# Typed edge passes of a graph network kernel: deeper look-ahead for masks, products, picks and type products, and the scan's turn-back moved forward

**Trace summary.** One profiled execution on the slowest core, in us unless ns is written; L12 is line 12 of the kernel. 1 busy time (PEld: TensorE's weight loads), 2 busy tenths in 40 slices (PEclk: granted clock), 3 DMA queues, 4 the chain that ended last, 5 costly groups with the idle time before them and its releaser, 6 DMA issues.

```text
span 10320.9 us, 166744 instructions
## 1 busy us (share of the span) xinstructions
PE 7380.4 (72%) x47814; PEld 5073.0 (49%) x47814; DVE 5668.8 (55%) x10584; ACT 1843.0 (18%) x4749; POOL 5982.8 (58%) x5797
## 2 busy tenths in 40 slices
PE   3888577777777377777776677777776677777775
PEld 3777455555555255555554344444444344444443
DVE  9999655555555544444444455555554455555554
ACT  0767322222222100000000100000001100000000
POOL 1333566666666466666665566666665566666665
PEclk7999788888888699988998788888887788888887
DMA  5100133333333122222222222222222222222222
GB/s 226 70 14 15 47 93 95 93 94 93 95 93 93 47 64 64 65 64 65 66 65 56 87 63 63 63 63 64 63 62 68 78 63 63 63 63 64 63 62 56
DMA packets 696071, 734.83 MB, mean 71 GB/s; under 512 B 344179, under 2 KB 407027, under 8 KB 693108
## 3 DMA queue, kind: packets, MB, share of 16 engines
q1 hardware_dynamic: 396198, 327.23, 10.8%
q0 software_dynamic: 185600, 197.76, 10.7%
q10 hardware_dynamic: 114198, 208.88, 5.3%
HBM read 428.29 MB, written 305.03 MB: 71 GB/s over the span
## 4 chain that ended last, share of the span: by engine, by line
PE 54%; DVE 16%; issue 14%; another core or an unknown queue 11%; DVEq 3%; ACT 2%; POOL 1%; DMA 0%; ACTq 0%; POOLq 0%; SPq 0%
PE ps L1840 34%; PE ps L1861 6%; DVE picked_nodes L1326 4%; PE ps L1888 3%; PE ps L1728 2%; DVE gat L1409 2%; PE ps L1924 2%; PE ps L1695 2%; PE ps L1700 1%; DVE big L1313 1%; PE ps L1914 1%; DVE oh L1107 1%; POOL big L823 1%; DVE shared L1420 1%
## 5 line engine op out<-in xcount | busy, mean ns | idle before, releaser
L813 POOL DMA_INDIRECT gat<-typed_table,idx x2738 | 2714.2, 991 | 1706.6 <-PE ps L1888 663.2
L813 POOL DMA_INDIRECT gat<-node_table,idx x2640 | 2618.1, 992 | 1660.1 <-issue 794.4
L1840 PE MATMUL ps<-big 128*128 128x320 bf16 x14700 | 2600.5, 334 | 341.3 <-issue 184.8
L1840 PEld LDWEIGHTS ps<-big 128*128 128x128 bf16 x14700 | 1571.6, 109 | 1157.5 <-issue 346.0
L1326 DVE SCALAR_TENSOR_TENSOR picked_nodes<-node_ids,nodes_in_groups,ps 128x320 f32<-128x320 f32 x882 | 481.7, 546 | 2891.4 <-remote 1256.0
L1840 PE MATMUL ps<-shared,big 128*128 128x320 bf16 x11760 | 2027.3, 333 | 50.3 <-DVE big L1313 50.3
L1840 PEld LDWEIGHTS ps<-shared,big 128*128 128x128 bf16 x11760 | 1295.0, 110 | 1038.2 <-issue 471.6
L902 ACT COPY dmp<-ps 128x256 f32<-128x256 f32 x1568 | 580.6, 370 | 6045.0 <-PE ps L1924 3145.3
L1888 PE MATMUL ps<-ident,gat 128*128 128x128 f32 x3136 | 712.5, 314 | 1027.2 <-DVE gat L1409 550.6
L1888 PEld LDWEIGHTS ps<-ident,gat 128*128 128x128 f32 x3136 | 409.6, 155 | 1195.6 <-issue 1163.4
L1446 DVE TENSOR_TENSOR_SCAN scn<-flags,scn,ps 128x256 f32<-128x256 bf16 x1176 | 871.2, 741 | 1.2 <-DVE scn L1446 0.6
(11 more groups left out here) (307 smaller groups left out, 7366.7 us busy)
## 6 DMA issues: line engine op xcount, KB each, us to landing
scan_rows<-dmp ACTq DMA_DIRECT2D x784, 256.0 KB
flags<-keep_and_type_rows SPq DMA_DIRECT2D x784, 128.0 KB
spread_table<-tsl SPq DMA_DIRECT2D x101, 576.0 KB
shared<-spread_table SPq DMA_DIRECT2D x196, 288.0 KB
group_rows<-node_group_rows SPq DMA_DIRECT2D x392, 128.0 KB
gat<-typed_table,idx POOLq DMA_INDIRECT x2738
gat<-node_table,idx POOLq DMA_INDIRECT x2640
typed_table<-shared SPq DMA_DIRECT2D x20, 1280.0 KB
```

What stands on the lines that cost most here:

```text
L813: nc.gpsimd.indirect_dma_start(gat[:, k, g // ST, g % ST, :], None, table[:, :], bass.IndirectOffsetOnAxis(ap=idx[:, k, g:g + 1], axis=0)) ...
L1840: last = nc.tensor.matmul(product_bank(q, n), by[:, n % 2, a, :], rows[:, t, a, :, :].rearrange("p d b -> p (d b)"), start=a == 0 and t == ...
```

**Old kernel.**

- runs, median (lowest to highest): 10361.47 us (10352.99 to 10361.53)
- profiled execution, its own time: 10322.73 us
- its span, first to last instruction: 10320.9 us
- mean granted TensorE clock: 0.833
- PE / DVE / POOL / ACT busy, share of the span: 72% / 55% / 58% / 18%
- passes 3 and 4, each: about 2140 us

**Computes.**

```python
xs = x[src]
c = comp[edge_type]
m = c[:, 0:1] * (xs @ basis[0])
for b in range(1, basis.shape[0]):
    m = m + c[:, b:b + 1] * (xs @ basis[b])
agg = segment_sum(m * inv_deg[:, None], dst, num_segments=n_nodes)
return agg + x @ root + bias
```

**Modification.** Only passes 3 and 4 change. Masks are made six superchunks ahead (before: four), products five (three), picks three (two), type products two (one). The choice of the type stays one ahead, but now comes first of the three in VectorE's step. Masks and products now use two halves and two banks in turn. The turn-back of the previous scan moves ahead of type product and product.

```diff
-MASK_AHEAD = {1: 3, 2: 3, 3: 4, 4: 4}
+MASK_AHEAD = {1: 3, 2: 3, 3: 6, 4: 6}
+TYPE_AHEAD = 2
+PICK_AHEAD = {1: 1, 2: 1, 3: 3, 4: 3}
...
+        def half(q, n):
+            return BY_PRODUCT[q].index(n) % 2 if q in TYPED else n % 2
...
-            return bank(7 if q == MLP else 6 + n % 2, JB * D)
+            return bank(7 if q == MLP else 6 + half(q, n), JB * D)
... (ScalarE)
-                        s1, c1, n1, there = place(s, c, n, 1)
-                        if there and n1 in BY_PRODUCT[q]:
-                            act.wait_ge(s_xt, typed_until(q, c1, n1 + 1))
-                            since(act, s_all, typed_until(q, c1, n1))
-                            nc.scalar.copy(x_col, bank(5, P)).then_inc(s_xk, 1)
+                        s1, c1, n1, there = place(s, c, n, TYPE_AHEAD)
+                        if there:
+                            keep_sources(c1, n1)
... (VectorE, mask_groups)
+                if q in TYPED:
+                    since(dve, s_pgt, products_until(q, c, n) - 1)
...
-                v.tensor_tensor(to[:, n % 2, :, :], ...
+                v.tensor_tensor(to[:, half(q, n), :, :], ...
... (VectorE, step)
-                        for ahead, work in (((2, pick_nodes), (4, mask_groups), (1, choose_types)) if q in TYPED
+                        for ahead, work in (((1, choose_types), (3, pick_nodes), (6, mask_groups)) if q in TYPED
... (TensorE, multiply_rows)
-                            since(pe, s_xr, picked_until(q, c, n) - products_until(TYPED[0], 0, 0))
+                            since(pe, s_xr, typed_until(q, c, n) - 1)
... (TensorE, step)
-                    s1, c1, n1, there = place(s, c, k, 1)
+                    s1, c1, n1, there = place(s, c, k, TYPE_AHEAD)
... (after the transposes of the step)
+                    if q in TYPED and live(lag):
+                        turn_back(s, k)
                     if typed_next:
                         multiply_types(s1, c1, n1)
                     multiply_some(s, c, k, live, range(0, 4 if mlp else 5))
...
-                    if live(lag):
+                    if q not in TYPED and live(lag):
+                        turn_back(s, k)
```

More of the change, by code:

```diff
@@ L867, in edge_pass, with keep_sources @@
                 lag = 3 if q == MLP else 1
+                def keep_sources(c, n):
+                    if n not in BY_PRODUCT[q]:
+                        return
+                    act.wait_ge(s_xt, typed_until(q, c, n + 1))
+                    since(act, s_all, typed_until(q, c, n))
+                    nc.scalar.copy(x_col, bank(5, P)).then_inc(s_xk, 1)
+                if q in TYPED:
+                    for n in range(TYPE_AHEAD):
+                        keep_sources(0, n)
                 def step(s, c, n, live):
@@ L1309, in mask_groups @@
                 dve.wait_ge(s_grl[h], 16 * (product_loads(q) + c + 1))
-                since(dve, s_pgt, products_until(q, c, n - 1) if n else products_until(q, c, 0) - (K - 1 in BY_PRODUCT[q]))
+                if q in TYPED:
+                    since(dve, s_pgt, products_until(q, c, n) - 1)
+                else:
+                    since(dve, s_pgt, products_until(q, c, n - 1) if n else products_until(q, c, 0) - (K - 1 in BY_PRODUCT[q]))
                 to = masks_typed if q in TYPED else masks
-                v.tensor_tensor(to[:, n % 2, :, :], grows[:, n, :].unsqueeze(1).to_broadcast([P, JA, P]),
+                v.tensor_tensor(to[:, half(q, n), :, :], grows[:, n, :].unsqueeze(1).to_broadcast([P, JA, P]),
                                 grp_id[:, :, :], ALU.is_equal).then_inc(s_msk, 1)
@@ L1390, in edge_pass @@
                         mask_groups(q, s, 0, s)
-                        if s < MASK_AHEAD[q] - 2:
-                            pick_nodes(q, s, 0, s)
+                    for s in range(PICK_AHEAD[q]):
+                        pick_nodes(q, s, 0, s)
                 link(v.memset(scn[:, 1, SH - 1:SH], 0.0))
@@ L1839, in multiply_rows @@
                         for t in range(3):
-                            last = nc.tensor.matmul(product_bank(q, n), by[:, n % 2, a, :],
+                            last = nc.tensor.matmul(product_bank(q, n), by[:, half(q, n), a, :],
                                                     rows[:, t, a, :, :].rearrange("p d b -> p (d b)"),
@@ L1849, in multiply_some, with turn_back @@
                         multiply_rows(s1, c1, n1, groups)
+                def turn_back(s, k):
+                    b1 = (k - lag) % 2
+                    pe.wait_ge(s_scan, nth(q) * NS + s - lag + 1)
+                    since(pe, s_evac, nth(q) * NS + s - lag - 1)
+                    pe.sem_inc(s_go_pe, 1)
+                    for g in range(GH):
+                        last = nc.tensor.transpose(bank(2 + b1)[:, g * P:g * P + P],
+                                                   by_edge(scn[:, b1, :], g), ident[:, :])
+                    last.then_inc(s_back, 1)
                 def turn_sources(s, c, n):
@@ L1866, in edge_pass @@
                         multiply_rows(s, 0, s)
+                    if q in TYPED:
+                        for s in range(TYPE_AHEAD):
+                            if s in BY_PRODUCT[q]:
+                                turn_sources(s, 0, s)
+                                multiply_types(s, 0, s)
                 def step(s, c, k, live):
                     b = k % 2
-                    s1, c1, n1, there = place(s, c, k, 1)
+                    s1, c1, n1, there = place(s, c, k, TYPE_AHEAD)
                     typed_next = q in TYPED and live(0) and there and n1 in BY_PRODUCT[q]
```

**Estimate beforehand.** A serial chain of 10.87 us a pair was taken to bound the typed passes; falling to 9.2 us, (10.87 - 9.2) x 195 x 2 = 651 us less, it gave 9705 us on the runs, range 9570 to 9960.

**Effect.** The kernel now needs 1.3% less time.

The change makes the kernel faster by 1.3%, a fifth of what I had forecast: 10228.0 us median (10225.5 to 10234.9, 4 runs) against 10361.2 in the same series, ratio 0.987, 95% interval 0.986 to 0.988. My forecast was 9705, my range 9570 to 9960.

The account below looks back on a forecast made before the run.

Parts of the forecast that it names:

- What TensorE can deliver: TensorE in typed passes: with stalls as in pass 2 it needs 8.3 us a pair, 8.75 at clock 0.90.
- POOL's 8.95 us: POOL in typed passes: seven gathers a pair at 0.979 + 0.30 us each, the next bound below 10.87 us.
- The term 9.2: Typed passes' pair after the change: 9.2 us, not POOL's 8.95, as the ring evens out most, not all, of TensorE's lateness.
- What bounds the kernel now: Typed passes: a serial chain of product, pick, turn, type product, 10.87 us a pair; POOL not the bound at present.
- Look-ahead: Typed passes: VectorE's 2.64 us wait and TensorE's 3 us wait go; the 2.29 us wait for the type product shrinks.
- Turn-back, 0.9 us: TensorE, typed passes: the moved turn-back waits for the scan 0.45 us twice a pair; bounds 0 and 1.5 us.
- Stalls of 3 us: TensorE: 86 waits in 1500 us of pass 2, one each 17.4 us, about 3 us each, expected as often in typed passes.
- Start of a pass, 0: Before the typed loop: an extra product and mask and an early type product, taken as 0, bounds -5 to +10 us a pass.
- Clock 0.85 to 0.95: TensorE's granted clock in typed passes expected to rise from 0.81 to 0.85 to 0.95, as idle time shrinks.
- Rival C: TensorE's clock stays down at 1.2 GHz in typed passes: a pair 12.9 us, kernel slower at 11150 us; chance 0.03.
- A: Typed passes: TensorE's stalls bind, not POOL; 9.7 us a pair, 9903 us; chance 0.25.
- D: Typed passes: no change, another chain of the same length takes over, a pair stays at 10.9 us; chance 0.03.

Follow-up runs that it names:

- the ring of four: Against the kernel after, POOL may run three superchunks ahead instead of seven in the typed passes; 10358.3 us beside 10507.6 for the kernel before, ratio 0.986.
- the paused run: Kernel after plus two waited-for POOL memsets ahead of the three gathers of each superchunk with a product; 10381.2 us beside 10507.6 for the kernel before, ratio 0.988.
- the kernel with zeros: Kernel after with the typed product's moving rows set to zero behind their split; 10341 us beside 10458 for the kernel before.
- that with half the columns: Kernel after with each typed product matmul over 160 columns instead of 320; 10294 us beside 10458 for the kernel before.

**Why the prediction was wrong.**

**The failed step** has two places. The one that made the number is under "What TensorE can deliver": the stalls "as often as in pass 2", 3 us in each 17.4, put on TensorE alone, and beside them "the ring of 8 slots evens out most" of it. I had read the sign, "remote" behind a full-speed product, but took it as TensorE's own, at random, in parallel with POOL's 8.95 us. It is tied to POOL: TensorE's signals due late in a run of gathers are held and come 1.1 to 2.1 us behind its end in the rows shown (about one held keep in nine starts sooner, within the run). POOL needs those signals for free slots, so it mostly runs to the end of its slots first, and the times add up: 8.6 for the run, 1.5 until the signals, the rest until POOL's next gather, 10.5 in all. A ring can't even that out, since it is the end of POOL's run that lets the signals through (the ring of four and the paused run say the same). The term 9.2 measured 10.5; 1.3 us x 390 is 520 us, nearly the whole miss.

The other place is "What bounds the kernel now". I took the 10.87 us for a serial chain of the item and wrote that at present POOL is not the bound. But 10.87 was already the run of seven gathers and a gap, 8.6 and 2.3 us, and the leg of 5.7 us "until the product is out" held over a microsecond in which the product was done and not announced. So the look-ahead took away waits that had lain mostly beside the run of gathers.

Step by step:
- *Look-ahead.* The wait before the pick went, as forecast. The wait of choose for the type product, 2.29 us in the pair of the earlier trace rows, was 1.7 us on average in pass 4 (234.8 in 135) and is 1.5 (236.8 in 155). TensorE's wait for the pick, which I gave as 3 us, was 2.0 us in that pair and 2.2 on average (418.9 in 194). In its place the type product now waits 3.0 us for the keep, and the keep for the held turn.
- *TensorE's 6.0 us of work a pair.* Right: with one gather left and the clock at 1.00 a pair takes 1201.4 / 391 x 2 = 6.15 us.
- *Turn-back, 0.9 us.* Wrong, it costs nothing: those 6.15 us contain it, undoing the move loses about 0.3%, and the move alone costs 0.2%.
- *Stalls of 3 us.* The figure has no row: 495.8 us in 86 waits is 5.8 us each. How much of such a wait is TensorE's lateness the rows do not say.
- *POOL's 8.95 us.* Right for the gathers, wrong as the whole bound.
- *Start of a pass, 0.* The stretches between the scans grew by 13.3 and 26.0 us in the profiled execution. I tried nothing on this, and its cause stays open; between passes 3 and 4 the kernel with zeros shows 192.1 us, that with half the columns 170.0, that after 185.8 and that before 159.8.
- *Clock 0.85 to 0.95.* It is 0.83, since TensorE still stands idle. Rival C did not come: with the products alternating between two banks the clock rose from 0.81 to 0.83. The rule that the prediction set beside it (the Trainium skill, TensorE: Matmul & The Clock Gate, "A second HAM failure mode: psum-queue depth-cycling") speaks of short idles between groups of matmuls. With one gather left the clock is 1.00, but there TensorE is busy for 1198 of 1208 us and leaves hardly an idle, so that run does not test the rule.
- *Rivals.* A ("TensorE's stalls bind", 9903) had the right culprit and the wrong law; D (a new chain of the same length) was nearest in time, and I gave it 0.03. The mark I had set for A, POOL idle for the transposes, is there, mostly under the name "remote".

What TensorE and POOL share that holds the signals is not settled, nor what starts the hold, nor why half of the items escape it when the product has 10 matmuls.

**What to carry to other kernels.**

Where an idle time is put down to an unknown queue, look at the consumers: several that start closer together than the producer's jobs can end point to late news and not late work. Look in the trace of the old kernel too, before its period is laid to one chain. Before two engines' loads are set side by side as parallel bounds, ask whether a stall of one is ended by the idling of the other; then they add. Taking one engine's work out (here the gathers) finds such a tie in one run, where three runs on the suspected engine found nothing.

**What the hardware showed.**

- TensorE's completions, not its work, were held late in runs of seven and more gathers back to back: in the kernel after the keep starts 3.3 us behind its turn in the middle case of pass 3, at most 11.5, and where held mostly 1.0 to 2.2 us after the last gather ended. With one gather per superchunk it is 0.31 to 0.38 us in nearly all pairs. A pause of 2.2 us in POOL's gathers replaced the gap.
- Held completions of four jobs arrived within 0.12 us, where the jobs take 0.56 us.
- The record of a matmul does not tell when its result is announced: 9.7 us lay between a turn and its keep in the kernel with a third of the product.
- A semaphore increment on TensorE's sequencer took 0.15 us from start to start; 32 of them left TensorE idle for 5.1 us in the pair shown, 5.3 on average.
